# Attention unrolled: transposed scores spread over eleven slots, values and sums of a key tile in one block, four query/key slots, values read in place

### Which function is being tuned?

```python
# x (16, 100, 512), context (16, 361, 512); 16 query heads, 4 key/value heads, head size 32
def xattn(query, key, value, mask, Wq, Wk, Wv, Wo):
    Q = (query @ Wq).reshape(b, q_len, G, Hpg, dh) / sqrt(dh)
    K = (key @ Wk).reshape(b, kv_len, G, dh)
    V = (value @ Wv).reshape(b, kv_len, G, dh)
    scores = einsum('bqghd,bkgd->bghqk', Q, K) + m * rel          # ALiBi slopes times key - query
    scores = where(mask, scores, neg)
    w = softmax(scores, axis=-1)
    return einsum('bghqk,bkgd->bqghd', w, V).reshape(...) @ Wo

def ffn(x, w_gate, w_up, w_down, ln_weight):                      # 512 -> 2048 -> 512, 8-bit x, ternary w
    h = silu(bit_linear(x, w_gate)) * bit_linear(x, w_up)
    return bit_linear(rms_norm(h, ln_weight), w_down)

x = x + tanh(g_xattn) * xattn(layernorm(x), ctx, ctx, mask, Wq, Wk, Wv, Wo)
x = x + tanh(g_ffn) * ffn(layernorm(x), w_gate, w_up, w_down, ln_weight)
```

### What does the change do?

All attention loops are unrolled into straight code. The table `BEHIND` now names for each slot the kind, how many batches old, and the unit: in the steady step seven of the eight slots hold transposed scores, units 0 to 3 of the batch before and 4 to 11 of the one before that. The four value products and four sum products of a key tile are one block with one semaphore. The maxima are turned in slot 0 of the next step, behind the first block. Queries and keys have four slots (the third of them lies over space of the key projection and is filled when that is over) and are loaded two steps ahead. Values are read from `v_all`. `row_max` has two buffers. The first output tile is rounded at step 14, its projection is issued behind slot 0 of the step after the last scores, and the first two gate/up blocks lie between the last transposed scores; the last waits for the quantised weights come ahead of unit 4 of the last batch.

```diff
-QK_STEPS = [6, 9, 11]
+QK_STEPS = {6: 0, 9: 1, 11: 3}
+SLOTS = 4
+LATE_SLOT = 2
+STEPS = B + 2
-NORMALISE_BEHIND = [1, 2, 3]
-BEHIND = {0: [("s", 1)], 1: [("v", 2)], 2: [("s", 2)],
-          3: [("t", 0), ("t", 1)], 4: [("t", 2), ("t", 3)], 5: [("t", 4), ("t", 5), ("v", 0), ("t", 6)],
-          6: [("t", 7), ("s", 0), ("t", 8)], 7: [("t", 9), ("v", 1), ("t", 10), ("t", 11)]}
+NORMALISE_BEHIND = {3: (0, 1), 5: (2,)}
+BEHIND = {0: [("t", 2, 4), ("t", 2, 5), ("pv", 2, 0), ("turn", 1, 0), ("t", 2, 6), ("t", 2, 7)],
+          1: [("t", 2, 8)],
+          2: [("t", 2, 9), ("t", 2, 10)],
+          3: [("t", 2, 11), ("pv", 2, 1)],
+          4: [("t", 1, 0)],
+          5: [("t", 1, 1), ("t", 1, 2), ("pv", 2, 2)],
+          6: [("t", 1, 3)],
+          7: []}
...
-            def attention_step(b, slot, turn):
-                store_max(b - 1, (slot + 2) % 3)
-                if not (isinstance(b, int) and (b == 1 or b + 1 >= B)):
+            def attention_step(b):
+                store_max(b - 1)
+                if 2 <= b < B - 2:
                     sp.wait_ge(st_done, (b - 1) * UNITS)
-                    load_qk(b + 1, (slot + 1) % 3)
-                    sp.wait_ge(pv_done, (b - 1) * 3)
-                    load_v(b + 1, (slot + 1) % 3)
+                    load_qk(b + 2)
...
             def attention_step(b):
-                turned_max(b - 1)
-                exps(b - 2, late)
-                log_sums(b - 3)
-                inverse_sums(b - 3)
-                keep_pv(b - 2)
-                exps(b - 1, early)
+                if b >= 2:
+                    exps(b - 2, 4, 5)
+                if b >= 3:
+                    log_sums(b - 3)
+                    inverse_sums(b - 3)
+                if b <= B:
+                    turned_max(b - 1)
+                if b == B + 1:
+                    xq_round(0)
+                if b >= 2:
+                    exps(b - 2, 6, 7)
+                if b == B + 1:
+                    xq_out(0)
+                if b >= 2:
+                    exps(b - 2, 8, 9, 10, 11)
+                if b <= B:
+                    exps(b - 1, 0, 1, 2)
+                if b >= 2:
+                    keep_pv(b - 2)
+                if b <= B:
+                    exps(b - 1, 3)
...
+            def values_and_sums(b, kt):
 
                 n = KT_USED[kt]
+                pe.wait_ge(exp_done, b * UNITS + G * (kt + 1))
+                if kt == 0 and b > 0:
+                    pe.wait_ge(o_copied, b * 2)
                 for g in range(G):
+                    nc.tensor.matmul(bank[2][32 * g:32 * g + 32, 0:HQ], v_all[0:n, b, kt * P + DH * g:kt * P + DH * (g + 1)],
+                                     p_t[0:n, kt * G + g, :], start=(kt == 0), stop=(kt == 2), tile_position=(0, 32 * g))
+                for g in range(G):
                     mm = nc.tensor.matmul(bank[3][32 * g:32 * g + 32, 0:HQ], ones_keys[0:n, :], p_t[0:n, kt * G + g, :],
                                           start=(kt == 0), stop=(kt == 2), tile_position=(0, 32 * g))
                 mm.then_inc(pv_done, 1)
...
-            for b in range(1, 3):
-                attention_step(b, b, 0)
-            triples_loop(pe, 3, 12, attention_step)
-            attention_step(15, 0, 5)
+            for b in range(1, B):
+                for u in range(PAIRS):
+                    scores(b, u)
+                    behind(b, u)
...
+            behind(B, 0)
             attention_out(0)
-            for u in range(PAIRS):
-                behind(B, B % 3, B // 3, u)
+            for u in range(1, PAIRS):
+                behind(B, u)
+
+            pe.wait_ge(quant_done, QN)
+            scores_t(B - 1, 4)
+            scores_t(B - 1, 5)
+            values_and_sums(B - 1, 0)
+            scores_t(B - 1, 6)
+            scores_t(B - 1, 7)
             turn_xq(0)
-            for u in range(OLD_PAIRS):
-                behind(B + 1, (B + 1) % 3, (B + 1) // 3, u)
-            pe.wait_ge(quant_done, QN)
+            scores_t(B - 1, 8)
+            scores_t(B - 1, 9)
+            values_and_sums(B - 1, 1)
+            gate_up(0, (0,))
+            scores_t(B - 1, 10)
+            scores_t(B - 1, 11)
+            gate_up(0, (1,))
+            values_and_sums(B - 1, 2)
             ffn_steps(pe, ffn_step)
```

More of the change, by code:

```diff
@@ L135, in flamingo_block @@
     r_a = place[0]
-    qs = [new(f"qs{i}", [ROWS, G, HQ], F32R) for i in range(3)]
-    ks = [new(f"ks{i}", [ROWS, G, SKP], F32R) for i in range(3)]
-    v_slot = [new(f"v_slot{i}", [KT, 3 * P], F32) for i in range(3)]
+    (qs_late, ks_late), r_wo = over(r_c, ("qs_late", [ROWS, G, HQ], F32R), ("ks_late", [ROWS, G, SKP], F32R))
+    qs = [qs_late if i == LATE_SLOT else new(f"qs{i}", [ROWS, G, HQ], F32R) for i in range(SLOTS)]
+    ks = [ks_late if i == LATE_SLOT else new(f"ks{i}", [ROWS, G, SKP], F32R) for i in range(SLOTS)]
     r_p = place[0]
@@ L163, in flamingo_block @@
     nm_t = new("nm_t", [2 * H, SQ], F32R)
-    row_max = new("row_max", [SQ, H], F32)
+    row_max = [new(f"row_max{i}", [SQ, H], F32) for i in range(2)]
     inv_sum = new("inv_sum", [P, HQ], F32)
@@ L175, in flamingo_block @@
     assert e <= r_a
-    (wo_f, wo_h, wo_l, lnw, oh, ol), e = over(
-        r_c, ("wo_f", [P, HPG, D], F32), ("wo_h", [P, HPG, D], F32R), ("wo_l", [P, HPG, D], F32R),
-        ("lnw", [P, F], F32), ("oh", [P, HPG, P], F32R), ("ol", [P, HPG, P], F32R))
+    (wo_f, wo_h, wo_l), e = over(
+        r_wo, ("wo_f", [P, HPG, D], F32), ("wo_h", [P, HPG, D], F32R), ("wo_l", [P, HPG, D], F32R))
     assert e <= r_i
+    (oh, ol), e = over(r_wo, ("oh", [P, HPG, P], F32R), ("ol", [P, HPG, P], F32R))
+    (lnw,), e = over(r_c, ("lnw", [P, F], F32))
+    assert e <= r_wo
     (xb0, xb1, x1_0, x1_1, xd, xq_f, xq, act0, act1, ident_b), e = over(
@@ L269, in flamingo_block @@
         kh_ready, kl_ready = sem("kh_ready"), sem("kl_ready")
-        qk_in = [sem(f"qk_in{i}") for i in range(3)]
-        v_in = [sem(f"v_in{i}") for i in range(3)]
+        qk_in = [sem(f"qk_in{i}") for i in range(SLOTS)]
         s_done, s_maxed = sem("s_done"), sem("s_maxed")
@@ L309, in abs_count, with qk_count @@
             return (n if n < ABS_EARLY else n - ABS_EARLY) // 2 + 1
[L311 to L314, removed]
+        def qk_count(b):
+            return 96 * (b // SLOTS + 1) + (32 if b % SLOTS == LATE_SLOT else 0)
         def ffn_steps(eng, step):
@@ L369, in _, with load_qk @@
                     load_ct(s)
-            def load_qk(b, slot):
-                q, n = q_scratch[bass.ds(b, 1)], "o t (d g) n -> (o t d) g n"
+            def load_qk(b):
+                slot = b % SLOTS
+                q, n = q_scratch[b:b + 1], "o t (d g) n -> (o t d) g n"
                 for rows, src in ((qs[slot][0:2 * DH], q), (qs[slot][2 * DH:3 * DH], q[:, 0:1])):
@@ L389, in _ @@
                 if b in QK_STEPS:
-                    i = QK_STEPS.index(b)
+                    i = QK_STEPS[b]
                     if i == 0:
@@ L431, in load_xb @@
                 sp.dma_start(xb[par][0:rows, :], x_rows[bass.ds(t * P, rows)]).then_inc(xb_in[par], 16)
-            load_xb(0, 0)
-            load_xb(1, 1)
-            attention_step(B, B % 3, B // 3)
+            for b in range(1, B + 1):
+                attention_step(b)
+                if b == 14:
+                    sp.wait_ge(pv_done, 36)
+                    load_xb(0, 0)
+                    load_xb(1, 1)
+            sp.wait_ge(st_done, (B - 1) * UNITS)
+            sp.dma_start(lnw[:, :], ln_w.rearrange("(a n) -> a n", a=1).broadcast_to([P, F])).then_inc(lnw_in, 16)
             def store_out(t, par, rows=P):
@@ L639, in _, with exps, turned_max @@
                 ctx_step(b)
-            def exps(b, units, first=False):
+            def exps(b, *units):
                 for j in units:
                     act.wait_ge(st_done, b * UNITS + (j + 1))
-                    if j % G == 0 and not first:
+                    if j % G == 0 and b > 0:
                         act.wait_ge(pv_done, b * 3 - (2 - j // G))
                     nc.scalar.activation(p_t[:, j, :], bank[j % 2][0:KT, 0:HQ], ACT.Exp).then_inc(exp_done, 1)
-            def turned_max(b, first=False):
+            def turned_max(b):
                 act.wait_ge(nm_turned, b + 1)
-                if not first:
+                if b > 0:
                     act.wait_ge(nm_in, b * 32)
@@ L696, in xq_out @@
                                      ACT.Identity, bias=minus_mid).then_inc(xq_ready, 1)
[L698 to L706, removed]
-            def attention_step(b):
-                turned_max(b - 1)
-                exps(b - 2, late)
-                log_sums(b - 3)
-                inverse_sums(b - 3)
-                keep_pv(b - 2)
-                exps(b - 1, early)
-            with act.Fori(3, B) as b:
-                attention_step(b)
[L718 to L725, removed]
+            def attention_step(b):
+                if b >= 2:
[19 more added lines that the diff above has]
```

(90 more changed lines are left out.)

67 lines of the change are left out of this document (21 added, 46 removed).

### Where does the old version spend its time?

The page is one execution under the profiler, slowest core; times in us unless marked ns, Lnnn a source line. Parts: engine busy times, 40 slices in busy tenths (PEclk is TensorE's granted clock), DMA queues, the critical chain, the costliest instruction groups (busy, mean ns, idle before and its releaser), DMA issues.

```text
span 600.2 us, 9654 instructions
## 1 busy us (share of the span) xinstructions
PE 528.8 (88%) x3106; PEld 317.2 (53%) x3106; DVE 360.9 (60%) x671; ACT 344.0 (57%) x578; POOL 216.1 (36%) x238
## 2 busy tenths in 40 slices
PE   2799599889679998999998998788999999999994
PEld 1799599789433343444443434244555555555442
DVE  3883274245626857666677474346767676777651
ACT  2344678543236545556655455546777777777762
POOL 0010000002812452525345533035555555555540
PEclk9999799979869979899999698888999999999997
DMA  7869989999525667577668560000111011111000
GB/s 193 252 238 321 331 318 338 254 252 249 184 100 126 159 139 164 139 165 162 160 139 203 136 154 16 17 1 0 36 37 36 35 35 35 35 36 35 28 19 26
DMA packets 31339, 79.60 MB, mean 133 GB/s; under 512 B 4515, under 2 KB 17923, under 8 KB 29391
## 3 DMA queue, kind: packets, MB, share of 16 engines
q1 hardware_dynamic: 26126, 54.06, 34.1%
q0 software_dynamic: 3456, 12.58, 7.3%
q10 hardware_dynamic: 1728, 12.58, 6.2%
HBM read 57.29 MB, written 9.85 MB: 112 GB/s over the span
## 4 chain that ended last, share of the span: by engine, by line
PE 55%; DMA 14%; ACT 9%; DVE 7%; issue 7%; SPq 5%; POOL 2%; ACTq 1%; POOLq 0%; DVEq 0%
PE wide L1289 10%; PE bank L1104 9%; PE bank L1187 7%; PE wide L1104 7%; PE bank L1199 5%; DMA ct<-ctx_t 5%; PE bank L1208 4%; PE wide L1173 4%; DMA qs<-nm_t 4%; PE bank L1309 4%; DMA ks<-m_scratch 3%; PE bank L1145 3%; SPq L377 2%; ACT yq L761 2%; ACT p_t L648 1%
## 5 line engine op out<-in xcount | busy, mean ns | idle before, releaser
L895 DVE TENSOR_REDUCE row_max<-wide 100x2 f32<-100x722 f32 x128 | 114.5, 905 | 70.5 <-PE wide L1173 70.5
L648 ACT ACTIVATE p_t<-bank 121x400 f32<-121x400 f32 x192 | 89.9, 504 | 60.8 <-PE bank L1187 58.2
L1289 PE MATMUL wide<-w_q,xq 128*128 128x512 bf16 (+1 forms) x416 | 97.6, 384 | 0.8 <-ACT xq L695 0.8
L1187 PE MATMUL bank<-qs,ks 103*121 103x400 f32 x192 | 74.8, 429 | 13.8 <-DMA qs<-nm_t 9.3
L520 POOL TENSOR_TENSOR z<-h,lnw 128x512 f32<-128x512 f32 (+1 forms) x52 | 66.5, 1279 | 30.6 <-DVE h L1015 30.2
L1173 PE MATMUL wide<-ks,qs 101*100 101x362 f32 x256 | 70.4, 361 | 3.9 <-DMA ks<-m_scratch 2.1
L1187 PEld LDWEIGHTS bank<-qs,ks 103*121 103x121 f32 x192 | 35.2, 195 | 68.0 <-ACT p_t L648 55.7
L491 POOL TENSOR_SCALAR w_q<-quant_in 128x1024 bf16<-128x1024 f32 x24 | 27.5, 1147 | 106.0 <-DMA ks<-m_scratch 105.1
L1289 PEld LDWEIGHTS wide<-w_q,xq 128*128 128x128 bf16 (+1 forms) x416 | 39.6, 100 | 48.9 <-issue 6.4
L736 ACT ACTIVATE act<-wide,small 128x512 f32<-128x512 f32 (+1 forms) x52 | 35.6, 687 | 49.7 <-PE wide L1289 38.9
L1173 PEld LDWEIGHTS wide<-ks,qs 101*100 101x100 f32 x256 | 40.2, 176 | 35.5 <-issue 30.0
(11 more groups left out here) (133 smaller groups left out, 892.5 us busy)
## 6 DMA issues: line engine op xcount, KB each, us to landing
quant_in<-w_ffn POOLq DMA_DIRECT2D x24, 512.0 KB, 4.9
ct<-ctx_t SPq DMA_DIRECT2D x16, 722.0 KB, 9.2
ks<-k_all SPq DMA_DIRECT2D x48, 181.0 KB
abs_b<-w_ffn ACTq DMA_DIRECT2D x8, 1024.0 KB, 7.6
q_scratch<-qhl SPq DMA_DIRECT2D x16, 400.0 KB, 4.5
qs<-q_scratch SPq DMA_DIRECT2D x16, 400.0 KB
abs_a<-w_ffn ACTq DMA_DIRECT2D x4, 1024.0 KB, 7.6
qs<-q_scratch SPq DMA_DIRECT2D x16, 200.0 KB
```

Source lines behind the costliest of these rows:

```text
L648: nc.scalar.activation(p_t[:, j, :], bank[j % 2][0:KT, 0:HQ], ACT.Exp).then_inc(exp_done, 1)
L895: nc.vector.tensor_reduce(row_max[:, 2 * u:2 * u + 2], wide[u % 2][0:SQ, :, 0:SK], AX_X, ALU.max).then_inc(s_maxed, 1)
L1187: nc.tensor.matmul(bank[j % 2][0:KT, 0:HQ], ks[slot][:, g, KT_AT[kt]:KT_AT[kt] + KT], qs[slot][:, g, :], start=True, stop=True).then_inc(s ...
L1289: mm = nc.tensor.matmul(wide[j % 2][0:rows, m, :], xq[:, c, 0:rows], w_q[:, m * C + c, 512 * j:512 * j + 512], start=(c == 0), stop=(c == ...
```

### How fast was the old version?

| | |
|---|---|
| time, median of 3 runs | 601.55 us (596.1 to 607.2) |
| profiled execution: its time, its span | 601.78 us, 600.2 us |
| mean granted TensorE clock | 0.939 |
| PE busy, whole span | 528.8 us (88%) |
| DVE, ACT, POOL busy, whole span | 360.9, 344.0, 216.1 us |
| 290 to 300 us (attention): PE, DVE, ACT busy, clock | 9.48, 6.89, 6.96 us, 1.00 |
| 330 to 340 us (attention): PE, DVE, ACT busy, clock | 9.84, 3.80, 4.82 us, 0.63 |
| 360 to 410 us, each 10 us: PE busy | 7.77, 8.35, 7.50, 7.68, 7.52 us |
| 170 to 250 us, PE waits for `qs<-nm_t` | 7.1 us in 3 waits, longest 5.4 us |

### What did the forecast say?

TensorE was taken to bound the attention's steady steps, through work and changes between kinds of matmul. 601.5 us less 17 us for the steps and 4 us at the feed-forward change gave 580.5, predicted as 581 us, range 568 to 597 us.

### What happened to the run time?

Run time went down by 3.3%.

The changed kernel takes 579.17 us (median of 4 runs, 576.54 to 580.26) against 603.44 us (596.1 to 607.2): a ratio of 0.9665, 95% interval 0.9568 to 0.9763. All ratios here are of each kernel's faster runs alone (before: 596.1 and 601.55 us), so this one lies nearer to 1 than that of the two medians. Besides being faster the changed kernel scatters less, 4 us between its fastest and slowest run against 11 us, four runs each. The profiled execution took 578.13 us with a span of 576.3 us and a mean granted clock of 0.956 (before: 600.2 us and 0.939). The transposed scores of a batch lie in seven slots, four to six of one step and zero to three of the next, not in eleven as the title has it.

What follows compares the result with a forecast made beforehand.

Steps and rivals of the forecast that it cites:

- Joining values and sums of a key tile: Steady attention step on TensorE: joining six blocks into three saves 3 x (0.14 + 0.16) = 0.9 us.
- the price of a change of kind: TensorE chain: score pair 0.50 us behind a block, 0.34 behind a transposed score; block 0.81 behind another kind, 0.67 behind a block.
- the spread of the transposed scores: Steady step: filling the steps' gaps removes waits for ScalarE's exponentials; with earlier query and key loads some 0.6 us.
- a way to the other side: Steady steps: joined blocks starve VectorE, maxima burst, TensorE waits 0.9 us twice a step, lower clock: 608 us; slower chance 0.04.
- Waits for exponentials and keys: Steady step: spreading transposed scores and loading queries and keys two steps ahead remove these waits, some 0.6 us.
- The net gain of an undisturbed step: Steady attention steps: net 1.2 us in each of 14 steps, 17 us in all.
- the give-back for waiting on row maxima: Steady step: two successive score pairs wait for a maximum and turning maxima inside slot 0 delays slot 1, costing 0.3 us.
- The floor of VectorE: Steady step: eight maxima are 7.2 us, with splits and normalising about 9.5 us, so the shorter step still fits.
- The turn to the feed-forward part: Between 360 and 410 us TensorE idles 11 us; earlier rounding and gate/up matmuls between last transposed scores close 4 us.
- The first wait for the stored maxima: TensorE's first wait for the stored maxima was said to stay.
- Reading values in place: Attention values: removes DMA traffic that nothing waits for, with no gain counted in the sum.

### Why was the prediction right in the time and wrong in several of its terms?

**The measured outcome and its cause.** The change took the kernel from 603.4 to 579.2 us. Two things carry it, about half each. First, queries and keys loaded two steps ahead instead of one: a kernel with the old order of work but all of the rest of the change takes 590.7 us, and with the load one step ahead it takes 602.1 us, no less than before; that is 11.4 us. Second, the new order, from 590.7 to 579.2 us, 11.5 us; that order both joins blocks and spreads the transposed scores. Unrolling alone measured 602.2 us, and with four slots and values read in place on top, but loads one ahead, 602.1 us: these parts gave nothing by themselves, though the fourth slot is what makes room for the earlier load.

**Joining values and sums of a key tile was forecast at 0.9 us a step, from the price of a change of kind: the direction was right, the price too high against the new spread.** With the new spread kept and the two halves of each block apart, the step was 12.64 us instead of 11.66 us and the kernel 591.5 us instead of 579.2 us. But 0.4 us of that 1.0 us a step is more waiting, for row maxima and for ScalarE's copy of the turned maxima, which the forecast had no term for; 0.6 us is left for the changes of kind, 0.2 us for each block joined and not 0.3 us. The Trainium skill, page "TensorEngine Tiling (Array Packing)", section "Key Properties", says that changing the tiling mode drains TensorE. The traces agree in direction: a block of 32-column products takes 0.81 us of the chain behind a full-width matmul and 0.67 us behind another such block.

**That this gain and the spread of the transposed scores add up was assumed, and is wrong.** The spread without joining gives nothing in time (591.5 us against 590.7 us in the old order): in the traces its steps take 12.75 us against 12.17 us for the undisturbed ones of the old order, but none of them meets a fall of the clock, where the old order met two that cost 7.5 us. Joining in the old spread gives 621.7 us, about 30 us worse than not joining there. In that kernel TensorE waits 8.6 us in 27 pieces for ScalarE's exponentials and 6.7 us in 15 for VectorE's split maxima, and its clock falls six times. The prediction had named a way to the other side, 608 us: VectorE runs dry, is asked for row maxima in bursts, and TensorE waits 0.9 us twice a step for them at a lower clock. The waits and the lower clock came in this kernel, but not that mechanism: it hardly waits for row maxima. That joined blocks pay with this new spread and not with this old one is shown; which part of the spread decides it is not.

**Waits for exponentials and keys were put at 0.6 us a step, 8 us in all; they were 0.4 us, and the earlier load does more than take them away.** Before, TensorE waited 3.5 us for exponentials and 2.1 us for keys in the steady steps, after 0.2 us. Yet the earlier load alone measured 11.4 us. Comparing one trace with the load one step ahead and one with it two ahead, both in the old order, the steps give 9.4 us: 7.1 us from 0.5 us a step less in the steps without a fall of the clock (waits for keys, for the small transfer of the maxima and for the split maxima all shrink), 2.3 us from shorter falls. The rest lies behind the last step. The prediction priced only the wait for keys.

**The missing term is the clock.** In the trace before, TensorE waited 0.74, 0.95 and 1.54 us for the stored maxima, and behind each wait the granted clock was 0.50 for about 7, 3.5 and 10 us. These three steps were 11.2 us longer than their neighbours, nearly half of the 23.9 us between the two spans. The prediction took the undisturbed step of 12.7 us for all 14, though one 10 us window with a clock of 0.63 was in the table of the profile before. The changed kernel has no such step. The Trainium skill, page "TensorE: Matmul & The Clock Gate", section "HAM oscillation — how this bites in real kernels", describes a wait for DMA of about 3 to 5 us that drops the clock to half so that the next piece of work starts cold. The traces show the same sequence behind much shorter waits, 0.7 to 2.3 us. They also show that it is no rule: behind waits of 0.93 and 1.31 us in one run the clock stayed at 1.00.

**The net gain of an undisturbed step was put at 1.2 us and was 0.97 us** (12.70 to 11.73 us): 13.5 us in 14 steps, not 17. Part of the shortfall is the give-back for waiting on row maxima, put at 0.3 us a step; it was 0.56 us (7.8 us in 14 waits from 180 to 345 us). The floor of VectorE, 9.5 us a step, held and was rightly not the bound: it was busy 129 of the 160 us from 180 to 340 us, 9.4 us a step.

**The turn to the feed-forward part was to gain 4 us. For the same work it gained about that, but by another sum.** From the last turn of the maxima on the change gains 1.3 us, but at that point the new order still has 2.5 to 3 us more work to do (an estimate from the lengths of the matmuls it has left). Two waits of 2.5 us for the first output tile, one for the projection's input and one for the rounded tile, went but for 0.25 us. But the first gate/up matmuls were moved ahead of the last block of values and sums, and behind that block nothing is left to do while its output is normalised and rounded. TensorE, end of the attention after:

```profile
363.45 1.90 PE L1255 MATMUL wide<-w_q,xq 128*128 128x512 bf16 x8
...
365.97 0.85 PE L1188 MATMUL bank<-p_t,ones_keys 121*32 121x400 f32 x8
372.71 0.76 PE L1092 MATMUL bank<-wo_h,oh 128*128 128x512 f32 x1 [5.89 <-issue]
```

The same place in the kernel with the old order of work but the rest of the change:

```profile
377.65 0.85 PE L1181 MATMUL bank<-p_t,ones_keys 121*32 121x400 f32 x8
378.66 3.40 PE L1257 MATMUL wide<-w_q,xq 128*128 128x512 bf16 x15 [0.16 <-issue]
384.38 0.76 PE L1081 MATMUL bank<-wo_h,oh 128*128 128x512 f32 x1 [2.33 <-issue]
```

In both, 5.9 us pass from the end of the last block to the output projection; there 3.4 us of gate/up matmuls fill them, here nothing does. Behind the longer gap the clock was at half for about 6.6 us, there for 3.4 us. No run moved the gate/up matmuls back in the changed kernel itself.

**The first wait for the stored maxima was said to stay; it grew from 5.4 to 9.6 us.** The fourth slot is filled late, and its loads are issued ahead of the first store. The queue of SyncE after:

```profile
161.18 1.12 SPq L380 DMA_DIRECT2D qs_late<-q_scratch  x2
162.35 1.93 SPq L382 DMA_DIRECT2D ks_late<-k_all  x3
164.32 0.68 SPq L384 DMA_DIRECT2D ks_late<-m_scratch  x1
...
165.52 1.23 SPq L410 DMA_DIRECT2D qs<-nm_t  x2
```

Before, the store was issued at 161.25 us. The other runs bear it out: unrolled but with three slots this wait was 2.2 us, and with four slots in the old order 11.6 us (loads two ahead) and 11.8 us (one ahead). For the same work, by the same estimate, the start loses about 4.5 us.

**In sum:** steps -17 forecast; measured -13.5 without the clock and -11.2 from its falls; start 0 forecast, about +4.5 for the same work; end -4 forecast, about -4. That the total came out within 2 us is luck in part: the clock term that was left out made up for steps and a start that were too hopeful. Reading values in place was priced at nothing; together with the fourth slot it measured nothing, and no run separates the two.

### What carries over to other kernels?

A wait of about 1 us on TensorE in a dense stretch can cost several times its length: look at the granted clock in the windows right behind it, price disturbed steps apart from undisturbed ones, and load bulk data well ahead: one step earlier was worth 11 us here, though the direct wait for keys was only 2 to 3 us. Joining blocks of one kind on TensorE saves the change between kinds (0.2 to 0.3 us each here), but the order must also keep the other engines' results coming in time; test the two together, since each alone gave nothing or about 30 us of loss here. Compare stretches between marks that stand for the same work done in both kernels. When work is moved forward into a gap at the end of a stage, ask what will fill the gap that it leaves.

### What did the runs show of the hardware that was not expected?

- How much TensorE waited did not decide whether the granted clock fell, nor did the length of a single wait (it fell behind one of 0.74 us and not behind one of 1.31 us): with values and sums apart in the new spread TensorE waited 12.5 us from 183 to 340 us in pieces of at most 0.8 us without one fall, while the kernel before waited 11.8 us from 180 to 368 us (3.8 + 3.5 + 2.1 + 1.3 us for maxima, exponentials, keys and split maxima, and 1.1 us for the rest), and its clock fell three times, behind single waits of 0.74, 0.95 and 1.54 us. With the old spread and joined blocks it once fell behind waits of only 0.41 and 0.20 us.
- The times scatter less where the clock does not fall: the old order with loads two ahead ranged over 17 us (585.0 to 602.0 us, 10 runs) and the kernel before over 20 us (592.6 to 612.2 us, 19 and 13 runs), both kernels with the new spread over 4 and 2 us, in four runs each. The longer runs of the kernel before have the lower mean clock: 0.934 to 0.943 at 609.9 to 612.2 us, 0.955 and 0.956 at 592.6 us.
- The 6.2 KB transfers of the maxima landed in 1.7 us at best and 1.8 to 2.6 us at the median of each steady stretch, but in up to 4.5 us before and 5.5 us with four slots loaded one step ahead. Holding the loads of queries and keys back until they had landed did not remove the waits for them (591.0 against 590.7 us); whether GpSimd's 512 KB loads of the weights cause them was not tested.
